# A spectral-mixing kernel: three PSUM hand-overs of the mixer's first pass put on shared bank queues

**Profile.** One profiled execution on the slowest core, in us unless ns is written; L12 is line 12 of the kernel. 1 busy time (PEld: TensorE's weight loads), 2 busy tenths in 40 slices (PEclk: granted clock), 3 DMA queues, 4 the chain that ended last, 5 costly groups with the idle time before them and its releaser, 6 DMA issues.

```text
span 899.9 us, 19310 instructions
## 1 busy us (share of the span) xinstructions
PE 769.2 (85%) x7348; PEld 537.6 (60%) x7348; DVE 539.0 (60%) x1004; ACT 453.3 (50%) x890; POOL 77.3 (9%) x64
## 2 busy tenths in 40 slices
PE   5979999788978956899889999997798896778994
PEld 4748785455754643388667688653566464535883
DVE  5975436676757797625610624558476659954464
ACT  4843526525642776444368343462456147943541
POOL 0000000000100000004620000000011000000166
PEclk9989999899999988999989999997999899989997
DMA  8757000004960000014468900000099100000044
GB/s 240 231 232 315 1 1 2 1 1 78 182 119 0 15 1 1 1 48 141 188 226 301 376 1 2 2 1 0 4 172 181 23 1 3 1 1 1 1 181 193
DMA packets 41584, 78.09 MB, mean 87 GB/s; under 512 B 1425, under 2 KB 34449, under 8 KB 35089
## 3 DMA queue, kind: packets, MB, share of 16 engines
q1 hardware_dynamic: 39184, 60.03, 18.6%
q0 software_dynamic: 2304, 16.78, 10.2%
HBM read 56.61 MB, written 20.19 MB: 85 GB/s over the span
## 4 chain that ended last, share of the span: by engine, by line
PE 54%; issue 24%; DVE 15%; POOL 3%; ACT 2%; DMA 1%; POOLq 0%; DVEq 0%; SPq 0%; ACTq 0%
PE bank_v L763 4%; PE bank_v L788 4%; PE bank_v L681 3%; PE bank_v L510 3%; PE bank_a L478 3%; PE bank_a L533 3%; POOL big L1247 3%; PE bank_v L960 3%; PE bank_a L510 2%; PE bank_v L439 2%; PE bank_a L494 2%; PE bank_v L455 2%; DVE big L1689 2%; DVE bn L1579 2%; PE bank_a L663 2%
## 5 line engine op out<-in xcount | busy, mean ns | idle before, releaser
L1247 POOL TENSOR_TENSOR big<-big 128x512 f32<-128x512 f32 x44 | 63.1, 1460 | 338.6 <-DVE big L1755 338.6
L881 PE MATMUL bank_a<-cst,big 128*128 128x128 f32 x256 | 43.3, 309 | 27.1 <-DVE big L1689 25.7
L1755 DVE TENSOR_TENSOR big<-bank_a,big 128x512 f32<-128x512 f32 x64 | 40.9, 682 | 36.3 <-PE bank_a L992 36.2
L1149 ACT ACTIVATE big<-bank_a,gs 128x512 f32<-128x512 f32 x64 | 38.8, 689 | 35.1 <-PE bank_a L494 35.1
L881 PEld LDWEIGHTS bank_a<-cst,big 128*128 128x128 f32 x256 | 32.0, 157 | 39.8 <-issue 21.6
L1652 DVE COPY h1w<-bank_v 128x512 f32<-128x512 f32 x64 | 41.3, 686 | 24.1 <-PE bank_v L788 23.8
L1240 POOL DMA_DIRECT2D big<-x x16 | 14.0, 875 | 479.4 <-DVE big L1658 479.4
L1124 ACT ACTIVATE za<-big 128x512 f32<-128x512 f32 x64 | 40.2, 629 | 27.1 <-DVE big L1563 13.0
L1228 ACT ACTIVATE big<-bank_v 128x512 f32<-128x512 f32 x48 | 28.7, 597 | 41.5 <-PE bank_v L960 41.5
L960 PEld LDWEIGHTS bank_v<-wgs,big 128*128 128x128 f32 x384 | 43.8, 192 | 9.1 <-issue 9.1
L960 PE MATMUL bank_v<-wgs,big 128*128 128x128 f32 x384 | 46.1, 278 | 0.0
(11 more groups left out here) (395 smaller groups left out, 1734.8 us busy)
## 6 DMA issues: line engine op xcount, KB each, us to landing
big<-x SPq DMA_DIRECT2D x16, 1024.0 KB, 16.5
big<-x POOLq DMA_DIRECT2D x16, 1024.0 KB, 8.2
out<-big SPq DMA_DIRECT2D x16, 1024.0 KB, 3.9
za<-x SPq DMA_DIRECT2D x16, 512.0 KB, 4.1
zb<-x SPq DMA_DIRECT2D x16, 512.0 KB, 4.5
head_tables<-big SPq DMA_DIRECT2D x1, 3328.0 KB, 29.2
big<-head_tables SPq DMA_DIRECT2D x1, 3328.0 KB, 13.0
col<-cols SPq DMA_DIRECT2D x1, 933.0 KB, 4.9
```

The costliest lines, as they stand in the source:

```text
L881: last = tr(A(n)[:, N * j:N * j + N], big2[:, at:at + N], ident)
L1247: tt(dst, dst, tile_rows(big1, g), ALU.add).then_inc(out_pool.sem, 1)
L1755: tt(tile_rows(big1, k), A(n)[:, :].rearrange("p (e n) -> p e n", e=2), tile_rows(big1, k), ALU.mult)\
```

**Timings so far.**

| | before |
|---|---|
| median of 3 runs | 901.75 us (901.65 to 906.88) |
| profiled execution | 901.65 us |
| its span | 899.9 us, mean granted clock 0.944 |
| PE busy | 769.2 us (85%) |
| VectorE busy | 539.0 us (60%) |
| ScalarE busy | 453.3 us (50%) |
| chain that ended last | PE 54%, issue 24%, DVE 15%, ACT 2% |

**Computes.**

```python
attn = instance_norm(attn + tokens, attn_norm_w, attn_norm_b)
h0 = instance_norm(attn.reshape(b * (C // 4), 4, H, W), norm2_w, norm2_b)
# fno_layer: irfft2 of mixed low modes, normalised, plus a 4x4 channel skip, then GELU
h1 = fno_layer(h0, mix_wr[0], ..., (H, W), norm=True, act=True)
h2 = fno_layer(h1, mix_wr[1], ..., (H, W), norm=True)      # begins with rfft2(h1)
out = instance_norm(h2, mon_w, mon_b) + attn
```

**Patch.** The four turns, `fw` and `zf` leave their own semaphores. The turned tiles become 32 units `h1t` of the V queue, so that they use V0 to V3 in turn. `fw` and `zf` become units of the A queue, in ScalarE's order of work: four tiles, `fw`, `zf`, then the next four tiles. In TensorE's order all four turns of a round stand behind `zf`. VectorE now alternates one scaling and one copy, where it did four copies and then four scalings. The four one-column products `turned`, which turn a bias, move into the unit `rows` 1 before them, and VectorE's addition of that bias moves ahead of the addition to `hc`.

```diff
-            ("inv1", 8), ("p1", 32), ("zh", 4), ("inv2", 8), ("p2", 16),
+            ("inv1", 8), ("p1", 48), ("zh", 4), ("inv2", 8), ("p2", 16),
-            ("rows", 2), ("turned", 4), ("o0", 2), ("var0", 1), ("inv1", 16), ("zh", 4), ...
+            ("rows", 2), ("o0", 2), ("var0", 1), ("inv1", 16), ("h1t", 32), ("zh", 4), ...
+def p1_unit(kind, k):
+    return AU("p1", FIRST_PASS.index((kind, k)))
...
+                    for q in range(4 * k):
+                        mm(V(n)[:, 2 * N + q:2 * N + q + 1], W("skip")[:, N - 32 * q:2 * N - 32 * q], sm[:, 33:34],
+                           start=True, stop=True)
                     mm(V(n)[:, at], ones, diag[:, at], start=True, stop=True).then_inc(vec_full.sem, 1)
...
                 def turn(g):
-                    pe.wait_ge(act_done.sem, act_done.emptied(b, AU("p1", g)))
-                    if g >= 2:
-                        pe.wait_ge(turn_done.sem, turn_done.at(b, g - 1))
+                    n = VU("h1t", g)
+                    pe.wait_ge(act_done.sem, act_done.emptied(b, p1_unit("tile", g)))
+                    pe.wait_ge(vec_done.sem, vec_done.free(b, n))
...
                     if group < GROUPS:
-                        layer_tiles(1, A, AU("p1", 4 * group), ...)
+                        layer_tiles(1, A, p1_unit("tile", 4 * group), ...)
                     if 2 <= group < GROUPS + 2:
                         k = group - 2
-                        pe.wait_ge(turn_done.sem, turn_done.at(b, 4 * k + 4))
-                        if k >= 1:
-                            pe.wait_ge(along_done.sem, along_done.at(b, 4 * k))
+                        n = p1_unit("fw", k)
+                        pe.wait_ge(vec_done.sem, vec_done.emptied(b, VU("h1t", 4 * k + 3)))
+                        pe.wait_ge(act_done.sem, act_done.free(b, n))
...
-                    if 1 <= group <= GROUPS:
-                        turn(4 * group - 4)
-                        turn(4 * group - 3)
                     if group >= 3:
                         k = group - 3
-                        pe.wait_ge(along_done.sem, along_done.at(b, 4 * k + 4))
-                        if k >= 1:
-                            pe.wait_ge(back_done.sem, back_done.at(b, 4 * k))
+                        n = p1_unit("zf", k)
+                        pe.wait_ge(act_done.sem, act_done.emptied(b, p1_unit("fw", k)))
+                        pe.wait_ge(act_done.sem, act_done.free(b, n))
...
                     if 1 <= group <= GROUPS:
-                        turn(4 * group - 2)
-                        turn(4 * group - 1)
+                        for j in range(4):
+                            turn(4 * (group - 1) + j)
...
-                for n in range(GROUPS + 1):
-                    if n >= 1:
-                        for k in range(4 * n - 4, 4 * n):
-                            dve.wait_ge(turn_full.sem, turn_full.at(b, k + 1))
-                            v.tensor_copy(h1w[...], banks_v[k % 2][:, :]).then_inc(turn_done.sem, 1)
-                    if n < GROUPS:
-                        for g in range(4 * n, 4 * n + 4):
-                            dve.wait_ge(act_done.sem, act_done.emptied(b, AU("p1", g)))
-                            ts(big1[:, at], big1[:, at], ay, sm[:, 49:50], ALU.mult, ALU.add).then_inc(y_scaled.sem, 1)
+                for g in range(TILES + 4):
+                    if g < TILES:
+                        dve.wait_ge(act_done.sem, act_done.emptied(b, p1_unit("tile", g)))
+                        ts(big1[:, at], big1[:, at], ay, sm[:, 49:50], ALU.mult, ALU.add).then_inc(y_scaled.sem, 1)
+                    if g >= 4:
+                        k = g - 4
+                        dve.wait_ge(vec_full.sem, vec_full.full(b, VU("h1t", k)))
+                        v.tensor_copy(h1w[...], V(VU("h1t", k))[:, :]).then_inc(vec_done.sem, 1)
```

More of the change, by code:

```diff
@@ L135 @@
 AU = Units([("st1", 32), ("st2", 8), ("xft", 4), ("xct", 2), ("rh", 4), ("wh", 4), ("pta", 1), ("whb", 2), ("ptb", 1), ("whc", 2), ("inv0", 8), ("y", 16),
-            ("inv1", 8), ("p1", 32), ("zh", 4), ("inv2", 8), ("p2", 16),
+            ("inv1", 8), ("p1", 48), ("zh", 4), ("inv2", 8), ("p2", 16),
             ("x2t", 32), ("abx", 8), ("af", 4), ("lead", LEAD), ("znt", 4), ("zz", 32)])
 VU = Units([("s2", 1), ("s2w", 1), ("s1t", 1), ("group", 2), ("s2t", 1), ("rows_gn", 1), ("xft", 4), ("sbc", 1), ("gram", 1), ("rh", 4), ("sc", 2), ("wh", 8), ("u", 2), ("bsum", 1), ("fy", 4), ("inv0", 16), ("mean", 1), ("y", 16),
-            ("rows", 2), ("turned", 4), ("o0", 2), ("var0", 1), ("inv1", 16), ("zh", 4), ("hc", 2), ("hm", 4), ("o1", 2), ("var1", 1),
+            ("rows", 2), ("o0", 2), ("var0", 1), ("inv1", 16), ("h1t", 32), ("zh", 4), ("hc", 2), ("hm", 4), ("o1", 2), ("var1", 1),
             ("inv2", 16), ("p2", 16), ("gn2", 1), ("bias", 2), ("ab", 16), ("zmean", 1), ("z", 4), ("zvar", 3), ("gate", TILES - LEAD)])
@@ L232, in bc @@
     return v.to_broadcast(shape)
-DVE_STEPS = 58
+DVE_STEPS = 59
 def build(nc, x, const, places, cols, vec, proj, kernels_dram, out):
@@ L338, in build @@
         shares_ready, gram_ready, gram_used = sig("shares_ready", 1), sig("gram_ready", 1), sig("gram_used", 2)
-        turn_full, turn_done, along_full, along_done, back_full, back_done = (
-            sig(n, m) for n, m in (("turn_full", 32), ("turn_done", 32), ("along_full", 32), ("along_done", 32),
-                                   ("back_full", 32), ("back_done", 32)))
         rows_ready, mixed, osq_ready = sig("rows_ready", 2), sig("mixed", 12), sig("osq_ready", 4)
@@ L782, in turn @@
                 def turn(g):
-                    pe.wait_ge(act_done.sem, act_done.emptied(b, AU("p1", g)))
-                    if g >= 2:
-                        pe.wait_ge(turn_done.sem, turn_done.at(b, g - 1))
+                    n = VU("h1t", g)
+                    pe.wait_ge(act_done.sem, act_done.emptied(b, p1_unit("tile", g)))
+                    pe.wait_ge(vec_done.sem, vec_done.free(b, n))
                     for j in range(4):
                         at = TILE * g + N * j
-                        last = tr(banks_v[g % 2][:, N * j:N * j + N], big2[:, at:at + N], ident)
-                    last.then_inc(turn_full.sem, 1)
+                        last = tr(V(n)[:, N * j:N * j + N], big2[:, at:at + N], ident)
+                    last.then_inc(vec_full.sem, 1)
                 for group in range(GROUPS + 3):
                     if group < GROUPS:
-                        layer_tiles(1, A, AU("p1", 4 * group), act_done, act_full, m1s[:, :], big1, group, False)
+                        layer_tiles(1, A, p1_unit("tile", 4 * group), act_done, act_full, m1s[:, :], big1, group, False)
                     if 2 <= group < GROUPS + 2:
                         k = group - 2
-                        pe.wait_ge(turn_done.sem, turn_done.at(b, 4 * k + 4))
-                        if k >= 1:
-                            pe.wait_ge(along_done.sem, along_done.at(b, 4 * k))
+                        n = p1_unit("fw", k)
+                        pe.wait_ge(vec_done.sem, vec_done.emptied(b, VU("h1t", 4 * k + 3)))
+                        pe.wait_ge(act_done.sem, act_done.free(b, n))
                         for part in range(2):
@@ L807, in _ @@
                                 to, run = runs(k, j)[part]
-                                dst = banks_v[2][32 * j:32 * j + 32, :].rearrange("p (s t) -> p s t", t=N)
+                                dst = A(n)[32 * j:32 * j + 32, :].rearrange("p (s t) -> p s t", t=N)
                                 src = h1w[:, TILE * j:TILE * j + TILE].rearrange("p (s t) -> p s t", t=N)
@@ L811, in _ @@
                                           skip_group_check=True)
-                        last.then_inc(along_full.sem, 4)
-                    if 1 <= group <= GROUPS:
-                        turn(4 * group - 4)
-                        turn(4 * group - 3)
+                        last.then_inc(act_full.sem, 1)
                     if group >= 3:
                         k = group - 3
-                        pe.wait_ge(along_done.sem, along_done.at(b, 4 * k + 4))
-                        if k >= 1:
-                            pe.wait_ge(back_done.sem, back_done.at(b, 4 * k))
+                        n = p1_unit("zf", k)
+                        pe.wait_ge(act_done.sem, act_done.emptied(b, p1_unit("fw", k)))
+                        pe.wait_ge(act_done.sem, act_done.free(b, n))
                         for j in range(4):
                             at = TILE * (k % 2) + N * j
-                            last = tr(banks_v[3][:, N * j:N * j + N], fwr[:, at:at + N], ident)
-                        last.then_inc(back_full.sem, 4)
+                            last = tr(A(n)[:, N * j:N * j + N], fwr[:, at:at + N], ident)
+                        last.then_inc(act_full.sem, 1)
                     if 1 <= group <= GROUPS:
-                        turn(4 * group - 2)
-                        turn(4 * group - 1)
```

(39 more changed lines are left out.)

**Effect.** The kernel now needs 0.84% more time.

| | before | after |
|---|---|---|
| median of 5 runs each | 905.25 us (901.65 to 906.88) | 910.94 us (909.52 to 912.15) |
| ratio to before, 95% interval | | 1.0084 (1.0059 to 1.0107) |
| profiled execution, its span | 901.65 us, 899.9 us | 911.62 us, 909.9 us |
| mean granted clock of it | 0.944 | 0.944 |
| PE, DVE, ACT busy | 769.2, 539.0, 453.3 us | 764.6, 539.3, 453.1 us |

The account below looks back on a forecast made before the run. TensorE was taken to bound the first pass. Terms of 3.2 + 3.0 + 0.5 - 0.75 - 0.5 gave 5.4 us per batch element, twice 10.9 us, plus perhaps 0.2 us each for the bias: 912.5 us, range 906 to 917.

Parts of the forecast that it names:

- The main cause: First pass, mid-round: `fw` gets the bank of the group's first tile, waits for its GELU and starts 1.0 us later.
- Four full rounds: First pass, four intervals between groups: each round about 6.6 us, 0.8 more than before, +3.2 us per batch element.
- 0.4 us saved: First-pass round: TensorE's wait for copies to free V0 or V1 and at hand-overs, some 0.4 us, saved by four V banks.
- hand-overs that no longer overlap: First-pass round: lost overlap at hand-overs adds some 0.2 us to each round.
- The later first `fw` behind the last tiles: End of the first pass: VectorE's later copies, spread by scalings, delay this `fw` some 3 us beyond 6.66 us.
- From it to the last `fw`: End of the first pass: the turns placed behind `zf` cost 0.5 us more per batch element.
- a last `zf` that its one bank no longer holds up: End of the first pass: the last `zf`, no longer held by its one bank, gives back 0.75 us.
- The first rounds: Start of the first pass: these rounds, with no `zf`, give back 0.5 us per batch element.
- the next tiles' wait for ScalarE to empty `zf`: First-pass round: next tiles wait until ScalarE has emptied `zf`, about 6.4 us after the round began, just hidden.
- the last term of the sum: `rows` path ahead of the first pass: the moved bias may add 0.2 us per batch element.

**Why the prediction was right, and which of its steps was off.**

The prediction was 912.5 us, within 906 to 917, with slower by over 1% as likeliest. Measured were 910.94 us against 905.25, a ratio of 1.0084 (1.0059 to 1.0107): slower, as forecast, but by 0.84% where 10.7 us or 1.2% were. So it fell into the class "within 1%", which had a chance of 0.34 against 0.60 for the likeliest.

The main cause is what it named. `fw`, the transform of a group of four tiles along the width, and `zf`, the turn back behind it, had a bank and a semaphore pair each. The A queue hands its four banks over in ScalarE's order, and on it `fw` gets the bank of the group's first tile and has to wait for that tile's GELU. TensorE idles 0.86 us there in every round, and the steady round takes 6.46 us instead of 5.81, at a granted clock of 1.00 both times. Putting `fw` and `zf` on that queue with nothing else changed gave rounds of 6.81 us and, over four executions, a ratio of 1.0140 (1.0081 to 1.0200). Taking `fw` off the queue again, onto a bank of its own, ended its wait for the GELU. Putting VectorE's four copies and four scalings back alone left the round at 6.46 us, so the interleaved copies don't make it.

The page *PSUM — Partial Sum Buffer* of the Trainium skill, section "PSUM bank collisions raise a hardware error", says that two engines must be kept apart by semaphores per bank and group of 32 partitions. `fw` writes all 128 partitions of the bank that the GELU reads, so by that page the wait can't just be left out; no run here tried it.

Term by term, per batch element (first and second):

- Four full rounds, forecast +3.2 us: +2.35 and +2.56 us. The round was forecast at 6.6 us and is 6.46. `fw` starts 0.93 us later in it (3.12 us instead of 2.19), where 1.0 was forecast, and the rest of the round gives back 0.28 us, where it was 0.4 us saved less 0.2 us for hand-overs that no longer overlap. No run tells these two apart.
- The later first `fw` behind the last tiles, forecast +3.0 us: +2.6 us (9.24 us behind them instead of 6.66). With VectorE's four copies in a row it was 7.87 us, so 1.4 us of it is the interleaving of copies and scalings.
- From it to the last `fw`, forecast +0.5 us: +0.2 us.
- From there to the transform of the columns behind the pass (`zh`), forecast -0.75 us for a last `zf` that its one bank no longer holds up: -1.0 us.
- The first rounds, forecast -0.5 us: -0.34 us in the first batch element, +1.07 us in the second, where the granted clock 3.3 to 10.6 us behind the start of the pass was 1.00 before and 0.77 after.
- That the next tiles' wait for ScalarE to empty `zf` is just hidden, ending about 6.4 us into the round: it is, ending at 6.27. It is the second wait: with a bank of its own for `fw` the round fell only to 6.30 us, and TensorE waited for this one.

The step that failed is the last term of the sum, that the bias put into the short stretch ahead of the pass may add 0.2 us per batch element. That is the size of VectorE's one small instruction there (0.22 us). But four one-column products now also stand ahead of the second of two row products, for which VectorE waits; they hold TensorE for 1.7 us, and 0.5 us of that passes while VectorE is still busy. From the first row product to the mixing it takes 5.16 us instead of 3.97. With the columns put back it was 3.97 us again, and with that part alone in the kernel before 5.16. So the mis-sized term is 1.2 us per batch element, not 0.2.

The sum over the touched places, 11.5 us in the profiled executions, is near the forecast 11.3, with errors that cancel, which is luck: 2.4 us of the 11.5 are the bias columns against a forecast of 0.4, 9.2 the pass against 10.9. The medians are only 5.7 us apart and the ratio says 7.6. The profiled execution of the kernel before, on which the sum was built, is its fastest (901.65 us, where its median of five is 905.25), and in stretches that the change leaves alone the granted clock moved single ones by +2.5 and -3.1 us. That the absolute time came within 2 us of the forecast is in part luck too: the time of the kernel before rose by 3.5 us from the median the forecast started from.

Executions at one granted clock fit the sum better. At a mean of 0.944 seven of the changed kernel took 910.8 to 912.2 us and four of the kernel before, on whichever chip, 901.7 to 903.3 us, some 9 us apart. The changed kernel had the higher clocks (0.939 to 0.948, where 29 executions of the kernel before on one chip had 0.929 to 0.946), and that makes the medians differ by less. Why it had them stays open. The clocks also account for a kernel with `fw` on its own bank and VectorE's copies in a row that measured 904.33 us, a ratio of 0.9954 (0.9930 to 0.9979), with a pass no shorter than before and the bias columns in the path: at a clock of 0.942 its executions took 904.2 to 905.7 us, those of the kernel before on the same chip 902.8 to 903.3 us. Not tried: `zf` on a bank of its own beside `fw` with the turns all behind it.

**What to carry to other kernels.**

A private bank turned into a unit of a shared rotation inherits a predecessor: count four units back in the queue's order and ask when that one is emptied, once for each unit and once for the first unit after it. Here the added banks removed a wait of 0.2 us per round, while the rotation they were paid with added one of 0.86. And a product without a consumer nearby that is put ahead of one with a consumer costs its time on TensorE, less what the waiting engine's own work covers: here 1.2 us of 1.7 for four single columns. Order the products of a short serial stretch by who waits.

**What the runs showed of the hardware.**

Four fp32 products of 128x128 weights with one column each held TensorE for 1.7 us, eight matmul records that start some 0.21 us apart: each product is two records. The product with 128 columns ahead of them, two records as well, held it for 0.78 us. So 128 times fewer columns only about halve the time, 0.43 us against 0.78, both at a granted clock of 0.50, which is the level of 1.2 GHz.

The granted clock wanders between executions of one and the same program, and the same code runs at another clock in another kernel. The same 104 matmuls took 22.13 us of PE at a mean of 0.93 and 24.57 us at 0.83. Ahead of them, in the 10 us from 171 us of the kernel before, TensorE was busy 3.45 us of 10 and its granted clock 0.65 on the mean, a mix of its two levels of 1.2 and 2.4 GHz. It stood at 0.50 through the 4.0 us from the first row product to the mixing, and how soon it rose again differed. The page *TensorE: Matmul & The Clock Gate* of the Trainium skill, Part 1, says that the throttled state is the default and that activity releases it, with a phase that varies between runs; the trace agrees: the clock was 0.50 behind a wait of TensorE of 5.76 us, and 0.93 on the mean over the 24.1 us behind that stretch, of which TensorE was busy 22.13; with the change it was 0.83 over the same code. Over 29 executions of the kernel before on one chip, times of 900.5 to 913.9 us went with mean clocks of 0.946 to 0.929, by a straight line through them some 7 us for 0.01 of the clock. So a change worth 2 or 3 us can't be seen in medians of ten runs, and is told by the lengths of its own stretch, or by executions at the same mean clock.
